# Writing the neutral rows of both GATv2 result tables in the first layer's stage

## What was changed

The fill of the neutral tiles and the writes of both tables move into `weighted_scatter`: VectorE fills two tiles at its start; SyncE waits for them and for the copy of x (`x1_copied`), then issues the 66 writes of `agg1` and the 66 of `agg2` back to back and waits for all of them. The projection stages keep their loads and stores. Bytes, addresses and sizes of the DMAs stay the same.

```diff
@@ weighted_scatter
-def weighted_scatter(nc, k, x, x1):
+def weighted_scatter(nc, k, x, x1, cleared_tables):
...
+        neutral = [ph.sb(f"neutral{i}", [P, table.shape[1]]) for i, (table, _) in enumerate(cleared_tables)]
+        neutral_ready, cleared = ph.sem("neutral_ready"), ph.sem("cleared")
...
         @block.vector
         def _(dve):
+            for buf, (_, heads) in zip(neutral, cleared_tables):
+                fill_neutral(nc, k, buf, heads, neutral_ready)
+
...
+        @block.sync
+        def _(sp):
+            R = k["rows"]
+            sp.wait_ge(neutral_ready, 2 * len(cleared_tables))
+            sp.wait_ge(k["x1_copied"], 16 * k["x1_copies"])
+            for i, (table, _) in enumerate(cleared_tables):
+                clear = clear_rows(sp, k, neutral[i], table, cleared)
+                pipeline(sp, R.tiles, UNROLL, [(0, clear)], R.tiles - 1)
+            sp.wait_ge(cleared, 16 * (R.supers + 1) * len(cleared_tables))
@@ node_projections (node_hidden alike, with agg2, lag 17 and heads 1)
-            sp.wait_ge(s["neutral_ready"], 2)
-            clear = clear_rows(sp, k, neutral, agg, cleared)
-            pipeline(sp, R.tiles, UNROLL, [(0, R.first(load)), (3, clear), (19, R.final(store))], R.tiles - 1)
-            sp.wait_ge(cleared, 16 * (R.supers + 1))
+            pipeline(sp, R.tiles, UNROLL, [(0, R.first(load)), (19, R.final(store))], R.tiles - 1)
...
         @block.vector
         def _(dve):
-            fill_neutral(nc, k, neutral, H, s["neutral_ready"])
@@ gnn
+        weighted_scatter(nc, k, x, x1, ((agg1, H), (agg2, 1)))
```

More of the change, by code:

```diff
@@ L770, in split_weights, with node_projections @@
     return n + 2
-def node_projections(nc, k, x1, wl, wr, xl, xr, agg):
+def node_projections(nc, k, x1, wl, wr, xl, xr):
     R = k["rows"]
@@ L810, in node_projections @@
         loaded, stored = ph.sems("loaded", U), ph.sems("stored", U)
-        neutral, cleared = ph.sb("neutral", [P, agg.shape[1]]), ph.sem("cleared")
-        names = ("neutral_ready", "weights", "order", "split", "stats", "moments", "root", "inverse", "shift", "normed", "turned",
+        names = ("weights", "order", "split", "stats", "moments", "root", "inverse", "shift", "normed", "turned",
                  "hT1_ready", "hT2_ready", "lp_ready", "rp_ready", "l_ready", "r_ready", "g_ready", "ab_ready",
@@ L1297, in combined_buffers, with node_hidden @@
     return b
-def node_hidden(nc, k, xl, agg, w2l, w2r, xl2, xr2, agg2):
+def node_hidden(nc, k, xl, agg, w2l, w2r, xl2, xr2):
     R = k["rows"]
@@ L1328, in node_hidden @@
         l_in, stored = ph.sems("l_in", U), ph.sems("stored", U)
-        neutral, cleared = ph.sb("neutral", [P, agg2.shape[1]]), ph.sem("cleared")
-        names = COMBINED + ("neutral_ready", "weights", "order", "split", "turned", "hT_ready", "hT1_ready", "hT2_ready", "op_ready",
+        names = COMBINED + ("weights", "order", "split", "turned", "hT_ready", "hT1_ready", "hT2_ready", "op_ready",
                             "lr_ready", "g_ready", "ab_ready", "own_ready", "own_kept")
@@ L1356, in store @@
                     sp.dma_start(ap, lr[S.q][0:p, i, 0:w, :]).then_inc(stored[S.q], 16)
[L1358 to L1361, removed]
+            pipeline(sp, R.tiles, UNROLL, [(0, R.first(load)), (17, R.final(store))], R.tiles - 1)
             for q in range(U):
@@ L1366, in _ @@
         def _(dve):
-            fill_neutral(nc, k, neutral, 1, s["neutral_ready"])
             dve.wait_ge(s["weights"], 16 * 2 * KC)
@@ L1625, in gnn @@
         edge_columns(nc, k, *ordered, ordered[1][1:E], x, x1)
-        weighted_scatter(nc, k, x, x1)
-        node_projections(nc, k, x1, W1l, W1r, xl1, xr1, agg1)
+        weighted_scatter(nc, k, x, x1, ((agg1, H), (agg2, 1)))
+        node_projections(nc, k, x1, W1l, W1r, xl1, xr1)
         edge_softmax(nc, k, "ed1", xl1, xr1, agg1, k["a1"], H)
-        node_hidden(nc, k, xl1, agg1, W2l, W2r, xl2, xr2, agg2)
+        node_hidden(nc, k, xl1, agg1, W2l, W2r, xl2, xr2)
         edge_softmax(nc, k, "ed2", xl2, xr2, agg2, k["a2"], 1)
```

## The computation

```python
# x (50000, 256) f32; src, dst (50000,) i32, dst sorted; edge_weight (50000,)
h = jnp.maximum(_layernorm(x), 0.0)
x = x + jax.ops.segment_sum(edge_weight[:, None] * h[dst], src, 50000)   # layer 0
h = jnp.maximum(_layernorm(x), 0.0)
x = x + gat(gat_relu(h))                                                # two GATv2 layers

def gatv2_conv(x, src, dst, Wl, Wr, att, bias, heads, ch, concat):      # self-loops appended
    xl = (x @ Wl).reshape(n, heads, ch)
    xr = (x @ Wr).reshape(n, heads, ch)
    g = xl[src] + xr[dst]
    e = jnp.einsum('ehc,hc->eh', jax.nn.leaky_relu(g, NEG), att)
    e_max = jax.ops.segment_max(e, dst, num_segments=n)
    p = jnp.exp(e - e_max[dst])
    denom = jax.ops.segment_sum(p, dst, num_segments=n)
    out = jax.ops.segment_sum((p / denom[dst])[:, :, None] * xl[src], dst, num_segments=n)
```

## Where the time went without the edit

| | us |
|---|---|
| kernel time, median of 3 | 8303.6 (8296.18 to 8310.69) |
| span of the profiled execution | 8301.0 |
| TensorE matmul busy | 5780.2 (70%) |
| VectorE busy | 6535.8 (79%) |
| ScalarE busy | 4121.6 (50%) |
| GpSimd busy | 4746.9 (57%) |
| DMA queue 0 (GpSimd's indirect DMAs) | 501.80 MB, 23.6% of 16 engines' span |
| DMA queue 1 (SyncE's DMAs) | 932.74 MB, 32.5% of 16 engines' span |

### Its profile

The page is one execution under the profiler, slowest core; times in us unless marked ns, Lnnn a source line. Parts: engine busy times, 40 slices in busy tenths (PEclk is TensorE's granted clock), DMA queues, the critical chain, the costliest instruction groups (busy, mean ns, idle before and its releaser), DMA issues. The chain is left out here.

```text
span 8301.0 us, 157219 instructions
## 1 busy us (share of the span) xinstructions
PE 5780.2 (70%) x28644; PEld 4600.7 (55%) x28644; DVE 6535.8 (79%) x31995; ACT 4121.6 (50%) x11975; POOL 4746.9 (57%) x4030
## 2 busy tenths in 40 slices
PE   1444444699999777777777699999977777777000
PEld 0333333699999544444444399999964444444000
DVE  1455444588888899999999799999977777777899
ACT  0222222466666455555555499999943333333233
POOL 1788888344444677777777511211157777777333
PEclk8556555799999666566666699999965555555555
DMA  8444444688888434444444487777722222233999
GB/s 272 78 79 79 79 79 79 202 300 305 304 299 306 138 117 127 134 138 138 144 145 146 148 289 277 280 271 279 280 82 74 79 83 86 88 89 90 320 345 327
DMA packets 606263, 1488.74 MB, mean 179 GB/s; under 512 B 74041, under 2 KB 229243, under 8 KB 596748
## 3 DMA queue, kind: packets, MB, share of 16 engines
q1 hardware_dynamic: 369532, 932.74, 32.5%
q0 software_dynamic: 226944, 501.80, 23.6%
q10 hardware_dynamic: 9456, 51.20, 1.5%
HBM read 831.40 MB, written 776.65 MB: 194 GB/s over the span
## 5 line engine op out<-in xcount | busy, mean ns | idle before, releaser
L1052 POOL DMA_INDIRECT ed_gl<-xl,ed_idx x788 | 1029.6, 1307 | 399.0 <-issue 224.5
L1236 PE MATMUL ed_acc<-ed_v,ed_same 128*128 128x512 f32 (+1 forms) x1576 | 1212.5, 871 | 0.0
L1488 PE MATMUL np_op<-np_w_part,np_hTa 128*128 128x258 f32 x6256 | 1043.6, 289 | 0.5 <-DVE np_hTb L1390 0.5
L1220 PE MATMUL ed_eb<-kept_ident,ed_e 128*128 128x128 f32 x1970 | 566.6, 403 | 673.5 <-DVE ed_e L1121 647.2
L1055 POOL DMA_INDIRECT ed_gr<-xr,ed_idx x788 | 847.8, 1076 | 240.1 <-issue 149.6
L1063 POOL DMA_INDIRECT agg<-ed_out,ed_last x788 | 819.4, 1040 | 260.5 <-issue 136.4
L966 POOL TENSOR_TENSOR np_g<-np_lr 128x516 f32<-128x516 f32 x391 | 508.1, 1300 | 718.9 <-DVE np_own L904 681.8
L1464 POOL TENSOR_TENSOR np_g<-np_lr 128x257 f32<-128x257 f32 x391 | 260.5, 666 | 1086.7 <-DVE np_own L1406 1036.0
L1488 PEld LDWEIGHTS np_op<-np_w_part,np_hTa 128*128 128x128 f32 x6256 | 860.8, 190 | 0.9 <-DVE np_hTb L1390 0.9
L1090 ACT ACTIVATE ed_p<-ed_dif 128x4 f32<-128x4 f32 (+1 forms) x788 | 160.8, 204 | 1401.1 <-DVE ed_dif L1195 1401.1
L992 PE MATMUL np_lp<-np_w_part,np_hTa 128*128 128x344 f32 x3128 | 777.9, 332 | 0.0
(11 more groups left out here) (173 smaller groups left out, 17525.9 us busy)
## 6 DMA issues: line engine op xcount, KB each, us to landing
agg<-np_neutral SPq DMA_DIRECT2D x65, 1560.0 KB
np_agg<-agg SPq DMA_DIRECT2D x65, 1560.0 KB
xl<-np_lr SPq DMA_DIRECT2D x65, 1548.0 KB
xr<-np_lr SPq DMA_DIRECT2D x65, 1548.0 KB
np_l<-xl SPq DMA_DIRECT2D x65, 1536.0 KB
agg<-np_neutral SPq DMA_DIRECT2D x65, 774.0 KB, 14.2
out_agg<-agg SPq DMA_DIRECT2D x65, 774.0 KB
xl<-np_lr SPq DMA_DIRECT2D x65, 771.0 KB, 3.5
```

What stands on the lines that cost most here:

```text
L1052: pool.indirect_dma_start(gl[t.slot][:], None, xl, bass.IndirectOffsetOnAxis(idx[t.slot][:, 0:1], 0), bounds_check=k["n"] - 1).then_inc(gl ...
L1220: ins = nc.tensor.transpose(eb[t.slot % 2][:, h, :], e[t.slot][:, h:h + 1].to_broadcast([P, P]), k["ident"][:])
L1236: nc.tensor.matmul(acc[q][:, 0:F], same[t.slot][:], v[q][:], start=True, stop=True).then_inc(s["acc_ready"], 1)
L1488: ins = nc.tensor.matmul(op[q][:, i, 0:G + 2], h[:, c * P:(c + 1) * P], w_parts[part][:, c, i, :], start=(n == 0), stop=(n == 3 * KC - 1))
```

## Expected

TensorE was taken to bound the projection stages, GpSimd's issues the scatter stage, a pair every 6.65 us. 8303.6 us plus 45 (0.35 us for 130 pairs) minus 2 gave about 8345 us, range 8295 to 8480.

## Measured

Change in run time: +2.8%.

The changed kernel took 8541.4 us (8535.18 to 8542.43, 4 runs), the kernel before 8306.3 us beside it: ratio 1.028, 95% interval 1.0267 to 1.0293, so 235 us slower. The forecast was 8345 us, 8295 to 8480. The profiled execution took 8535.2 us, its span is 8533.5 us, 232.5 us over the span before.

What follows compares the result with a forecast made beforehand.

Steps and rivals of the forecast that it cites:

- The direction: Whole kernel: slower by over 0.2%, chance 0.62, against 0.32 for within 0.2% and 0.06 for faster.
- The projection stages give back about 2 us: Projection stages, bound by TensorE: losing the writes saves only the neutral tile's fill, about 1 us each, 2 us in all.
- The adds land 0.95 us later, 1.7 us at most: Scatter stage: beside the writes the adds land 0.3 to 1.7 us later, likeliest 0.95 us.
- 0.6 us are to spare behind the landing: Scatter stage: a landing can come about 0.6 us later before it stretches the pair, leaving 0.35 us of 0.95.
- The writes take 880 us out of the free 0.52 of the engines, 130 pairs: Scatter stage: 156 MB of writes fit the DMA engines' free 0.52 in about 880 us, 130 pairs, ending before the stage.

## Review

### Why the prediction was wrong

The direction held, and so did the kind of mechanism: the projection stages gave back next to nothing, and the adds of the scatter stage landed later and delayed the next pair. The size was off by a factor of nearly six: about 41 us forecast, 235 us measured.

- **The projection stages give back about 2 us.** Right in kind. TensorE was full in both before and after, and their matmuls span 1195.3 and 1194.6 us in the first stage, 1306.1 and 1306.9 us in the second, while the DMA share fell from 0.89 to 0.64 and from 0.79 to 0.64. The fill of the neutral tile, which was to give 1 us a stage, gave 0.3 us at most ahead of the first.
- **The adds land 0.95 us later, 1.7 us at most.** This term of the sum failed most. Measured, a pair beside the writes took 11.0 us on average in place of 6.65, so its adds landed about 4.4 us later: in the pairs shown 3.4 us later beside the 2,080-byte pieces (5.68 us after issue against 2.25) and 5.5 us later beside the 1,032-byte ones (7.71). The only row behind the term had the gathers of two pairs 20.3 us apart beside the copy of x, whose packets are far longer, and no step led from that row to 0.95 us. Nor does the row show a landing time: by 68.5 us the gathers of four pairs had been issued, and the first two were ready for VectorE only at 81.68 and 101.98 us. It is the pace of a queue with several pairs in flight. And short packets didn't make the second queue harmless: beside the 2,080-byte pieces 4.3 packets of the writes, 89 ns each, went by for each packet of the indirect queue.
- **0.6 us are to spare behind the landing.** This step failed too. It counted 0.3 us from the landing to the next add; the traces have 0.9 us before and after. The spare time was thus nil, and the stage was bound not by GpSimd's issues alone, which take 6.55 us a pair, but by the landing, 0.1 us behind them. With the adds alternating between two tables, so that a pair waits only for the one before the last, the kernel took 49 us less even without any neutral rows in the stage. So every bit of a later landing went into the time.
- **The writes take 880 us out of the free 0.52 of the engines, 130 pairs.** Wrong as well, in the other direction. They took 584 us and 53 pairs, since they got more than the free part, 86% of the engines beside agg1. The waiting chain gave way. Fewer pairs were hit, each of them harder: 53 x 4.37 us = 232 us. With 130 pairs at that price it would have been 568 us, so two errors partly cancelled, by luck.

Two rows of the kernel before behind that reading of the gathers: the last gather of the fourth pair, and VectorE's second use of gathered rows (its first, in the same trace, starts at 81.68 us).

```profile
67.44 1.01 POOL L719 DMA_INDIRECT l_xd<-in_x_dram,l_gidx  x1 [0.31 <-issue]
...
101.98 0.75 DVE L685 BATCH_NORM_STATS2 l_st<-l_xd 128x6 f32<-128x256 f32 x2 [17.38 <-DMA l_xd<-in_x_dram,l_gidx]
```

**The main cause** is the serial wait in the scatter stage. There each pair of indirect adds may be issued only when the pair before has landed, and beside the neutral rows' writes the landing takes 5.7 to 7.7 us after the issue instead of 2.25 us. It is shown by moving the wait from the last pair to the one before the last, with the adds going to two tables in turn: with the neutral rows in the stage the kernel then took 8263.0 us, without them 8263.5 us, so the 235 us were gone, although the adds still landed 5.56 us after their issue. (Both kernels leave out the sums of every second pair, which stay in the second table.) That rules out the rival, that the indirect queue lacked engine time whatever it waits for: with more in flight it moved 12.02 MB in 150 us beside the writes, not 7.34 MB.

What sets the delay of one landing is shown in part. Moving agg1's rows alone cost 128 us, agg2's alone 131 us with half the bytes, so the cost doesn't go by the byte; a packet of 1,032 bytes took 81 ns and one of 2,080 bytes 89 ns. But with pieces six times as long the kernel still was 243 us slower: a landing took 13.4 us beside the 12,480-byte pieces and 8.8 us beside the 6,192-byte ones, and fewer pairs met it. So the cost doesn't go by the number of packets alone, nor by the engines' time on the writes, which fell from 487 to 377 us. The Trainium skill, "DMA: Bandwidth & Descriptors", section "Queues, rings and completion order", has each DMA engine go round its queues a whole packet at a time, with several descriptors in a packet. The traces agree that the two queues interleave on the same engines, of which the writes had 86.1% and the indirect queue 21.4%. A packet of the profile is about one row here (2,037 bytes on average beside rows of 2,080), so its ratios aren't counts of such turns, and they include the time in which the indirect queue had nothing to send: 6.1 packets of the writes for one of the indirect queue at 1,032 bytes, 4.3 at 2,080 and 1.5 at 11.1 KB, and 2.3 at 2,080 bytes once the indirect queue had more in flight. The exact rule by which an engine turns from one queue to the other stays open, and so does what part of a late landing arises in the memory and not at the engines; no run separates the two.

### What to carry to other kernels

A DMA share of 0.48 says how much can be moved, not how long one transfer takes: before putting bulk writes beside a chain in which each DMA waits for the one before, price them by the chain's landing time under load, and look whether the chain waits for the landing at all. Bulk writes belong beside an engine-bound stage with its loads in flight well ahead, such as these projections at a DMA share of 0.89 with TensorE full, where they cost nothing; or the chain is given a second transfer in flight first, after which the same writes cost nothing here either. A real kernel would still have to add the second table to the first, which no run here priced. Nor does more in flight help beside any traffic: beside the copy of x the gathers of several pairs were in flight, and a pair still became ready only every 18 us (81.68 to 189.66 us, six pairs on). The copy's packets had 55 KB each; whether their length is the reason wasn't tested. The queues from 60 to 210 us of the kernel before:

```profile
q1 hardware_dynamic: 800, 44.29, 86.2%
q0 software_dynamic: 853, 2.19, 7.5%
```

Measure the spare time from the landing to the next issue by a pair that visibly waits; an idle time put down to issue may hide a wait that is just met.

### What the runs showed of the hardware

- The engines can be full and still give a queue more, if it has more in flight: beside the same 2,080-byte writes the indirect queue had 21.4% of the engines with one pair of adds in flight and 34.9% with two, and the kernel lost no time in the second case.
- Halving a write's row from 2,080 to 1,032 bytes took only 8 ns off the 89 ns of its packet; the two tables, alone in the stage, cost 128 and 131 us.
- Pieces of 12,480 bytes carried more, 405 GB/s in all against 365, and still were no cheaper: the adds beside them landed 13.4 us after their issue.
- Beside 55 KB packets (2.6 us each, 0.862 x 16 x 150 us / 800) the indirect queue got 7.5% of the engines with several pairs of gathers in flight.
- GpSimd needs about 0.9 us from the landing of its adds, as VectorE sees it, to the start of the next add, of which only 0.4 us shows as idle time, put down to issue, in an undisturbed pair, since GpSimd issues gathers meanwhile.
